# Layer 2 of a two-layer graph network: another order of spreads, squares, adds and norms, and five quads instead of three on GpSimd

## The edit

On ScalarE, the first quad of the lot before is spread ahead of the squares of the next lot; it was behind them. On VectorE, the one-hots and adds of layer 2 come in another order: a lot's first quad is added between variance and message, its middle quads behind the message, its last quad in the norm of the next lot, where the adds were two quads late and woven into each step. In the last two lots (29 and 30, from 0) no add stands between the steps of a norm; the adds of quad 92, of 93 and 94, and of 95 come behind the messages. `LATE[2]` goes from 95 to 93, so quads 93 to 97 are spread by GpSimd instead of 95 to 97.

```diff
--- before.py
+++ after.py
@@ -66,7 +66,10 @@
 LOT_FIRST = tuple(sum(LOT_QUADS[:n]) for n in range(LOTS + 1))
 LOT_TILES = max(LOT_QUADS) * QUAD

-LATE = {1: QUADS - 1, 2: QUADS - 3}
+TAIL = LOTS - 2
+LATE_ADDS = ((LOT_FIRST[TAIL - 1] - 1,), tuple(range(LOT_FIRST[TAIL - 1], LOT_FIRST[TAIL])), (LOT_FIRST[TAIL],))
+LATE = {1: QUADS - 1, 2: QUADS - 5}

 COMBOS = [(0, 0, 0), (0, 1, 1), (1, 0, 1), (1, 1, 0), (1, 1, 1), (2, 1, 1)]

@@ -527,31 +530,32 @@
             stage_records(1)


-            for n in range(LOTS + 1):
-                quads = lot_quads(n - 1) if n > 0 else range(0)
-                for u in range(QUAD):
-                    if n < LOTS:
-                        t0, nt = lot_tiles(n)
-                        if u == 0:
-                            act.wait_ge(e["centred"], n + 1)
-                            nc.scalar.activation(square[:, 0:nt, :], cen[:, 0:nt, :], ACT.Square).then_inc(e["square"], 1)
-                            if n < GROUPS:
-                                act.wait_ge(dn[2]["centred"], n + 1)
-                                nc.scalar.activation(d2_sq[:, :, :], d2_cen[:, :, :], ACT.Square)\
-                                    .then_inc(dn[2]["square"], 1)
-                        if u == 1:
-                            act.wait_ge(e["var"], n + 1)
-                            nc.scalar.activation(e_std[:, 0:nt], e_var[:, 0:nt], ACT.Sqrt, bias=ln_eps[:, :],
-                                                 scale=1.0 / FEAT).then_inc(e["std"], 1)
-                            if n < GROUPS:
-                                act.wait_ge(dn[2]["var"], n + 1)
-                                nc.scalar.activation(d2_std[:, :], d2_var[:, :], ACT.Sqrt, bias=ln_eps[:, :],
-                                                     scale=1.0 / FEAT).then_inc(dn[2]["std"], 1)
+            def spread_of(quads, *us):
+                for u in us:
                     if u < len(quads) and quads[u] < LATE[2]:
                         spread_messages(2, quads[u])
-                if n < LOTS:
-                    act.wait_ge(e["message"], n + 1)
-                    nc.scalar.activation(rows(t0, nt), rows(t0, nt), ACT.Relu).then_inc(e["done"], 1)
+            for n in range(LOTS):
+                quads = lot_quads(n - 1) if n > 0 else range(0)
+                t0, nt = lot_tiles(n)
+                spread_of(quads, 0)
+                act.wait_ge(e["centred"], n + 1)
+                nc.scalar.activation(square[:, 0:nt, :], cen[:, 0:nt, :], ACT.Square).then_inc(e["square"], 1)
+                if n < GROUPS:
+                    act.wait_ge(dn[2]["centred"], n + 1)
+                    nc.scalar.activation(d2_sq[:, :, :], d2_cen[:, :, :], ACT.Square).then_inc(dn[2]["square"], 1)
+                spread_of(quads, 1)
+                act.wait_ge(e["var"], n + 1)
+                nc.scalar.activation(e_std[:, 0:nt], e_var[:, 0:nt], ACT.Sqrt, bias=ln_eps[:, :],
+                                     scale=1.0 / FEAT).then_inc(e["std"], 1)
+                if n < GROUPS:
+                    act.wait_ge(dn[2]["var"], n + 1)
+                    nc.scalar.activation(d2_std[:, :], d2_var[:, :], ACT.Sqrt, bias=ln_eps[:, :],
+                                         scale=1.0 / FEAT).then_inc(dn[2]["std"], 1)
+                spread_of(quads, 2, 3)
+                act.wait_ge(e["message"], n + 1)
+                nc.scalar.activation(rows(t0, nt), rows(t0, nt), ACT.Relu).then_inc(e["done"], 1)
+            spread_of(lot_quads(LOTS - 1), 0, 1, 2, 3)
             act.wait_ge(e["done"], LOTS)
             stage_records(2)

@@ -951,71 +955,79 @@
                                                in1=group_rows(n), op0=ALU.mult, op1=ALU.add).then_inc(dn[2]["done"], 1)


-            for n in range(LOTS + 1):
-                quads = lot_quads(n - 1) if n > 0 else range(0)
-                norm, dense = n < LOTS, n < GROUPS
-                for u in range(QUAD):
-                    q = quads[u] if u < len(quads) else -1
-                    if q > 1:
-                        first = first_cols(q - 2)
-                        wait(dve, dn[2]["done"], min(n, GROUPS))
-                    def add_late(j):
-                        if q > 1:
-                            add(2, q - 2, j, first)
-                    def hots():
-                        if q >= 0:
-                            one_hots(2, q).then_inc(hot_done[2], 1)
-                    if u == 0:
-                        hots()
-                        if norm:
-                            edge_sum(n)
-                        add_late(0)
+            def hots(q):
+                one_hots(2, q).then_inc(hot_done[2], 1)
+            def add_some(q, *js):
+                first = first_cols(q)
+                for j in js:
+                    add(2, q, j, first)
+            for n in range(LOTS):
+                p = lot_quads(n - 1) if n > 0 else range(0)
+                last, dense = n >= TAIL, n < GROUPS
+                carried = LOT_FIRST[n - 1] - 1 if n > 1 else -1
+                edge_sum(n)
+                if carried >= 0 and not last:
+                    first = first_cols(carried)
+                    add(2, carried, 0, first)
+                if dense:
+                    dense_sum(n)
+                if carried >= 0 and not last:
+                    add(2, carried, 1, first)
+                edge_centre(n)
+                if carried >= 0 and not last:
+                    add(2, carried, 2, first)
+                if dense:
+                    dense_centre(n)
+                if carried >= 0 and not last:
+                    add(2, carried, 3, first)
+                edge_var(n)
+                if len(p) > 1:
+                    hots(p[1])
+                if dense:
+                    dense_var(n)
+                early = len(p) > 1 and not last
+                if early:
+                    first = first_cols(p[0])
+                    add(2, p[0], 0, first)
+                if len(p) > 2:
+                    hots(p[2])
+                if early:
+                    for j in range(1, QUAD - 1):
+                        add(2, p[0], j, first)
+                edge_rstd(n)
+                if dense:
+                    dense_rstd(n)
+                edge_h(n)
+                if early:
+                    add(2, p[0], QUAD - 1, first)
+                edge_message(n)
+                if dense:
+                    dense_h(n)
+                if len(p) > 3:
+                    hots(p[3])
+                if dense:
+                    dense_out(n, QUAD * (p[0] + 1 if early else p[0] if n > 0 else 0))
+                if last:
+                    for q in LATE_ADDS[n - TAIL]:
+                        add_some(q, *range(QUAD))
+                    hots(LOT_FIRST[n])
+                else:
+                    rest = p[1:-1]
+                    if rest:
                         if dense:
-                            dense_sum(n)
-                        add_late(1)
-                        if norm:
-                            edge_centre(n)
-                        add_late(2)
-                        if dense:
-                            dense_centre(n)
-                        add_late(3)
-                    if u == 1:
-                        if norm:
-                            edge_var(n)
-                        add_late(0)
-                        if dense:
-                            dense_var(n)
-                        add_late(1)
-                        hots()
-                        add_late(2)
-                        add_late(3)
-                    if u == 2:
-                        if norm:
-                            edge_rstd(n)
-                        add_late(0)
-                        if norm:
-                            edge_h(n)
-                        add_late(1)
-                        if dense:
-                            dense_rstd(n)
-                        add_late(2)
-                        hots()
-                        add_late(3)
-                    if u == 3:
-                        if norm:
-                            edge_message(n)
-                        add_late(0)
-                        if dense:
-                            dense_h(n)
-                        add_late(1)
-                        hots()
-                        add_late(2)
-                        add_late(3)
-                if dense:
-                    dense_out(n, QUAD * max(LOT_FIRST[n] - 2, 0))
+                            dve.wait_ge(dn[2]["done"], n + 1)
+                        add_some(rest[0], *range(QUAD))
+                    hots(LOT_FIRST[n])
+                    for q in rest[1:]:
+                        add_some(q, *range(QUAD))
+                    if dense:
+                        dve.wait_ge(dn[2]["done"], n + 1)
+            for q in LATE_ADDS[-1]:
+                add_some(q, *range(QUAD))
             dve.wait_ge(dn[2]["done"], GROUPS)
             ends(2, QUADS - 2)


```

## The program it belongs to

```python
h = jnp.maximum(_layernorm(x, axis=-1), 0.0)
x = x + _L0_gnn_ref(h, edge_index, edge_weight1, edge_attr_3, edge_attr_5, L0_gnn_W)
h = jnp.maximum(_layernorm(x, axis=-1), 0.0)
x = x + _L1_gnn_ref(h, edge_attr_32, L1_gnn_eps, src, dst)

def _L1_gnn_ref(node_feat, edge_feat, eps, src, dst):
    m = jax.nn.relu(node_feat[src] + edge_feat)
    neigh = jax.ops.segment_sum(m, dst, num_segments=node_feat.shape[0])
    return (1.0 + eps[0]) * node_feat + neigh
```

## The kernel as it stood

| | us |
|---|---|
| time, median of 3 runs | 1705.88 (1705.29 to 1706.51) |
| the profiled execution's own time | 1702.81 |
| its span | 1701.0 |
| VectorE busy | 1300.3 (76%) |
| GpSimd busy | 1232.2 (72%) |
| ScalarE busy | 841.8 (49%) |
| TensorE busy, matmuls | 917.5 (54%) |

### One profiled run, no edit

How to read it: one execution, slowest core, us unless ns; L and a number is a source line. 1 busy time by engine, 2 the same in 40 slices (tenths; PEclk the granted TensorE clock), 3 DMA queues, 4 the chain that set the end, 5 groups by cost and what they waited for, 6 DMA issues and landing times.

```text
span 1701.0 us, 21873 instructions
## 1 busy us (share of the span) xinstructions
PE 917.5 (54%) x4470; PEld 615.2 (36%) x4470; DVE 1300.3 (76%) x3560; ACT 841.8 (49%) x3769; POOL 1232.2 (72%) x1282
## 2 busy tenths in 40 slices
PE   5665666665001776667676678902434434343477
PEld 2222323222000544434444446702333333333366
DVE  7998999998001888888888888946787877877788
ACT  0000000000000777767777775426878788787853
POOL 3777777777776777777777776767777777777566
PEclk9999985555555556665756657955555555555589
DMA  8941112111002111211112101742222222222127
GB/s 252 275 114 40 49 51 62 49 51 50 17 17 25 18 18 18 21 17 18 18 18 22 18 14 48 219 107 57 51 51 52 53 56 51 56 47 50 19 78 228
DMA packets 268853, 105.18 MB, mean 62 GB/s; under 512 B 121904, under 2 KB 266928, under 8 KB 268720
## 3 DMA queue, kind: packets, MB, share of 16 engines
q1 hardware_dynamic: 205552, 69.38, 16.9%
q0 software_dynamic: 37632, 21.55, 7.0%
q10 hardware_dynamic: 25536, 12.85, 2.8%
HBM read 56.53 MB, written 47.17 MB: 61 GB/s over the span
## 4 chain that ended last, share of the span: by engine, by line
POOL 62%; issue 25%; DVE 7%; PE 3%; DMA 1%; ACT 1%; DVEq 0%; ACTq 0%; POOLq 0%; SPq 0%
POOL h_rows L413 22%; POOL sorted_rows L396 20%; POOL recs L453 19%; DVE table L854 3%; PE acc L1080 2%; DVE oh L843 1%; DVE junk L614 1%; DVE table L767 1%; DVE hot L609 0%; ACT stage L509 0%; DMA x<-table 0%; DVE hot_lo L582 0%; PE acc L1047 0%; DVE oh L759 0%; DVE hot_hi L584 0%
## 5 line engine op out<-in xcount | busy, mean ns | idle before, releaser
L1080 PE MATMUL acc<-spots,oh 128*128 128x128 f32 x2352 | 499.8, 379 | 340.1 <-issue 278.1
L494 ACT ACTIVATE spots<-recs 128x32 f32<-128x32 f32 x3072 | 665.9, 309 | 2.7 <-DVE recs L807 2.6
L1080 PEld LDWEIGHTS acc<-spots,oh 128*128 128x128 f32 x2352 | 431.1, 275 | 448.3 <-issue 410.9
L396 POOL DMA_INDIRECT sorted_rows<-pay,rows_i x392 | 376.7, 961 | 152.9 <-issue 127.0
L413 POOL DMA_INDIRECT h_rows<-h,meta_i x392 | 378.0, 964 | 123.6 <-issue 119.2
L453 POOL DMA_INDIRECT recs<-x,src_c x392 | 370.6, 945 | 133.8 <-issue 122.5
L767 DVE TENSOR_TENSOR table<-table,acc 128x128 f32 x784 | 218.2, 278 | 75.8 <-PE acc L1080 62.3
L800 DVE TENSOR_TENSOR prod<-y,meta_i 128x576 f32<-128x576 f32 x196 | 147.6, 753 | 89.1 <-PE y L1097 88.5
L1047 PE MATMUL acc<-hot,k 128*128 128x208 f16 x390 | 137.9, 354 | 135.0 <-DVE hot L609 133.7
L614 DVE SCALAR_TENSOR_TENSOR junk<-k,bin_f,acc 128x208 f16<-128x208 f16 x392 | 165.7, 423 | 25.3 <-PE acc L1052 22.8
L467 ACT ACTIVATE d_sq<-y 128x896 f32<-128x896 f32 x28 | 25.7, 917 | 305.0 <-DVE y L647 305.0
(11 more groups left out here) (89 smaller groups left out, 1073.4 us busy)
## 6 DMA issues: line engine op xcount, KB each, us to landing
h<-h_new ACTq DMA_DIRECT2D x28, 448.0 KB, 3.1
dx<-x SPq DMA_DIRECT2D x28, 448.0 KB, 4.2
table<-in_x SPq DMA_DIRECT2D x13, 896.0 KB, 6.6
x<-table SPq DMA_DIRECT2D x6, 1792.0 KB, 8.1
out<-table SPq DMA_DIRECT2D x6, 1792.0 KB, 8.0
pay<-in_payload SPq DMA_DIRECT2D x14, 602.0 KB, 6.5
sorted_rows<-pay,rows_i POOLq DMA_INDIRECT x392
h_rows<-h,meta_i POOLq DMA_INDIRECT x392, 2.4
```

The source lines that it names most:

```text
L396: pool.indirect_dma_start(rows_out, bass.IndirectOffsetOnAxis(rows_i[:, t:t + 1], 0), pay[:, t * ROW:(t + 1) * ROW], None).then_inc(s["sor ...
L494: last = nc.scalar.activation(spots[:, q % TURNS, j, c, :], recs[:, t, 0:FEAT], ACT.Copy, scale=recs[:, t, FEAT + 1 + c:FEAT + 2 + c])
L1080: last = nc.tensor.matmul(acc[q % TURNS][:, j, :], oh[:, q % TURNS, j, :], spots[:, q % TURNS, j, :, :].rearrange("p c f -> p (c f)"), sta ...
```

## Expected

GpSimd's gathers bound the middle of layer 2, the loop of ScalarE and VectorE its end. Last message 7 us earlier, 4 us back for adds: 1705.9 - 3 = 1702.9 us, range 1698.5 to 1706.5 in 8 of 10 cases.

## Measured

New time over old: 0.9981, so close to no change.

The changed kernel takes 1701.64 us (median of 15 runs, 1698.92 to 1704.54), the kernel before 1705.29 us beside it (15 runs): 3.65 us less, ratio 0.9981 with a 95% interval of 0.9974 to 0.9988. The profiled execution took 1702.52 us, its span is 1700.6 us. That is hardly less than the 1701.0 of before, because in this execution layer 2 began later: its first gather is issued at 1116.82 us instead of 1113.21, behind code that the change leaves alone. So everything in layer 2 is counted from its first gather here. The first add of four windows (from it to the last instruction it takes 64.4 to 65.0 us in all eight kernels of this document) comes 1636.40 - 1113.21 = 523.2 us after it before, and 1636.22 - 1116.82 = 519.4 us after it now: 3.8 us earlier, about as much as the time gained.

The account below looks back on a forecast made before the run.

Parts of the forecast that it names:

- the loop behind the gathers: End of layer 2, after the gathers end at 1606.30: the loop of ScalarE and VectorE is the limit; gains lie there.
- two spreads handed to GpSimd: End of layer 2: two spreads of 3.49 us leave ScalarE for a GpSimd that idled 17.34 us, 7.0 us.
- spreading ahead of the squares: ScalarE, end of layer 2: should save about 1 us in each of three lots.
- adds that no longer stand between the last two norms: VectorE, last two lots: adds of quad 92 and a one-hot had stood there, about 3 us by estimate.
- the net of 3 us: End of layer 2: last message 7 us earlier, 4 us back for adds behind it, some 3 us remain.
- The middle of the layer goes at the gathers' pace: Middle of layer 2: GpSimd sets the pace, 35.2 us for seven quads, so a shorter ScalarE loop gives nothing.
- The last message comes 7 us earlier and 4 us of adds go behind it: End of layer 2: message 7 us earlier; eight more adds behind it, about half a microsecond each, cost 4 us.
- The adds that stand behind the message: VectorE after the last message: eight more adds, about half a microsecond each with the wait between, 4 us back.
- The strongest way to slower: VectorE's loop exceeds the gathers' 35.2 us by 0.7 us in twelve lot pairs, 8 us, near 1711 us; slower had 0.11.
- TensorE at the lower clock: TensorE just before the windows: more gaps might keep it longer at the lower clock, taking part of the gain; no size.

## Looking back

### Why the prediction was right, and where its terms were not

Main cause: at the end of the gathers, from lot 27 on (counted from 0, of 31), the norms fall out of step with the gathers and the loop of ScalarE and VectorE sets the pace; spreading a lot's first quad ahead of the next lot's squares fills the wait in which ScalarE, the busier of the two, stood still. ScalarE's order with the five late quads (93 to 97), VectorE left as it was, brings the first add of four windows ("first windows" below), counted from the first gather of layer 2 in the trace, from 523.2 to 512.8 us, 10.4 us forward (time ratio 0.9954, 95% interval 0.9940 to 0.9968). The late quads alone bring it 1.5 us forward (0.9989, 0.9979 to 1.0000), so ScalarE's order on top of them is worth about 9 us, and the two intervals lie apart. VectorE's two new orders, the one in every lot and the special one of the last two lots, give 6.6 us of that back, so that the whole change is left with 3.8 us of 10.4, and the time with 3.65 us (1705.29 to 1701.64, ratio 0.9981, 0.9974 to 0.9988).

The forecast of 1702.9 us was met partly by luck. Its direction and its limit, the loop behind the gathers, were right. But its gains (7.0 us for two spreads handed to GpSimd, about 3 for spreading ahead of the squares, about 3 for adds that no longer stand between the last two norms) add up to 13 us, of which it took 7 and did not say why; and the net of 3 us came out of an order on ScalarE worth more than it allowed, late quads worth less, and a price of VectorE's order that it did not have.

- *The middle of the layer goes at the gathers' pace, so the new order gives nothing there.* Right, though not because the first spread fills ScalarE's 41.5 us of waiting ahead of the twelve squares of 16-tile lots, as it said: after the change that wait is 44.0 us. In the traces the 392 gathers take 493.1 us from the first issue to the last end before and 494.4 after, and the sums of 16-tile lots follow the end of their last gather by 1.4 to 1.8 us before and, all but one, by 1.4 to 1.6 after. In the slowest kernel, 55 us behind, they took 492.4 us. The 1.3 us by which they ended later after the change were no part of the forecast; they make the gain in the trace smaller.
- *The first spread ahead of the squares saves about 1 us in each of three lots.* Right in size for the change as made: ScalarE's waits ahead of the squares of lots 26 to 28 fell from 6.67 to 3.47 us. But the new orders were worth more than those waits: in the changed kernel the relu of lot 28 came 4.7 us earlier (502.4 to 497.7 us after the first gather), ahead of anything that the late quads or the last two lots could change. With ScalarE's order and the late quads, but VectorE's old order, the waits fall to 1.32 us and the relu comes 9.2 us earlier, at 493.2. That was not foreseen: in the 47 us that begin 445 us after the first gather, VectorE's own waits for TensorE's products, 6.3 us before, go too.
- *Two spreads handed to GpSimd are 7.0 us for ScalarE.* Mis-sized. With the two quads put back on ScalarE and the rest of the change kept, the last message comes 4.4 us later, not 7.0; with the late quads as the only change, it comes 1.4 us earlier. Without the special order of the last two lots the two quads are worth 0.6 us at the first windows, with it 4.4. A spread that ScalarE no longer does counts only as far as ScalarE was what the last two norms waited for.
- *The last message comes 7 us earlier and 4 us of adds go behind it.* Both sizes held: the message came 7.9 us earlier, and from it to the first windows it took 12.51 us instead of 8.35, 4.2 us more, a net of 3.8 us. The make-up of the 7.9 us was another: 4.7 us were there at the relu of lot 28, by the orders of every lot, and only 3.3 came from the late quads and the last two lots, to which the forecast gave 7.0 and about 3.
- *The adds that stand behind the message are the price of the earlier message.* They are more than its price. With the adds of the last two lots put back between the steps of their norms and the rest of the change kept, the last message came 3.9 us later but the first windows 1.6 us earlier (ratio 0.9966, 0.9953 to 0.9979, which overlaps that of the change a little). In a row, each add waits 0.20 us for the one before; between the steps fewer of them do, 17 of 36 instead of 22.
- *VectorE's order in every lot.* The prediction gave it no price of its own. In the traces it costs 5.0 us: 517.8 us to the first windows with it and 512.8 without, both with ScalarE's order and the late quads and without the special order of the last two lots. Of these 5.0 us, 4.3 are there at the relu of lot 28 (497.5 against 493.2 us after the first gather), and 1.1 of them already in the gathers, which reached the end of lot 25 at 439.2 against 438.2 us. The times do not confirm the size: ratios of 0.9966 and 0.9954, about 2 us apart, with intervals that overlap. The trace shows how a cost may come: adds and a one-hot between a lot's message and the next lot's sum push that sum back, and ScalarE waits for the centre. In the same 47 us VectorE waited 3.0 us for an add just before and 2.5 us for the write of the dense nodes ahead of the adds; with its old order it waited 1.8 us and nothing. That step was not tried by itself.
- *The strongest way to slower: VectorE's loop becomes longer than the gathers' 35.2 us per pair of lots.* It did not happen, but it was near: VectorE's new order with ScalarE's old one took 39.55 us per pair and 1759.16 us in all. There VectorE waited 4.38 us for the product of a quad that ScalarE spread only behind the squares, and ScalarE 5.69 us for the next centre. Without ScalarE's new order, VectorE's is a loss.
- *TensorE at the lower clock.* In the 20 us before 1640 the granted clock was 0.81 before and 0.66 after, but the first windows came earlier all the same, and from them to the start of the last merge it took 54.6 us in both. It cost nothing that can be seen here.

The Trainium skill (Perfetto Trace Analysis, section Optimization Strategy) advises to look for the gaps on the most contended engine within one regime of a kernel and for what ends them. This case agrees: over the span ScalarE is 49% busy, but in those 47 us it is busy for 38.93, and what ended its gaps ahead of the squares was VectorE's centre.

Left open: ScalarE's new order with three late quads and VectorE's old order was not run, so what ScalarE's order does by itself, and what the late quads add to the best of these kernels, is not known.

### What to carry to other kernels

Where one engine feeds a loop at a fixed pace and the loop catches up, look at the stretch where the loop falls behind for good: as long as it keeps up, a wait of its busiest engine costs nothing; there it costs time. Fill such a wait with work that is ready, above all with work that the other engine of the loop will wait for. Small chained work did better here between the steps of a dependency chain than in a row behind it. Test the parts of a reordering on several engines one at a time: here ScalarE's part without VectorE's was worth more than the whole, and VectorE's (with the late quads) without ScalarE's cost 55 us.

### What the hardware showed beside this

VectorE's adds of 128x128 floats, each of which waits for a semaphore of the one before, start 0.49 us apart in a row (0.29 us long, 0.20 us of wait), while an unrelated instruction starts 0.2 us behind an add. The Trainium skill (VectorE: DVE Perf Modes, section The DRAIN you can't avoid) says of eight copies, which took 13.88 us with a semaphore after each or only after the last, that the semaphore costs nothing extra. For these short adds, which also wait on it, the trace differs, and the measurement decides.

The issue of indirect gathers is very regular: one per 1.25 us but for two gaps of 1.9 to 2.7 us, and 392 in 492.4 to 494.4 us in all eight kernels, whatever the other engines did. The beginning of layer 2, behind code that no kernel here changed, moved between 1113.2 and 1117.1 us from profile to profile, as much as the whole effect; only counting from the stage's own start made the parts comparable.
